# One attention and mixture-of-experts layer in one launch: the second half's token steps behind the first scores

## The edit

The token chain of the second half and the steps of IMG_B go into bank 6, side by side, and TEXT_B into banks 7 and 5, so that nothing of them lies in banks 0 to 3. The steps of the second half from "enhance" on are put behind the first half's keys and between the score steps, on all engines. POOL multiplies the text keys by the decays. The transfers of the patches and of their weights are split in two, the parameters go in three pieces, in another order, and the tables of constants (mean, spinor sum, position) are made on the chip. The decay tables are made ahead of the first half's enhance step.

```diff
-MATS = [("center", D), ("ones_mean", D), ("coord_spinor", D), ("pos", PATCHES), ("embed", D), ("spinor_sum", D),
+MATS = [("center", D), ("coord_spinor", SPINOR_AT + SPINOR), ("embed", D), ("pos", PATCHES), ("head_mask", HEADS),
         ("tok_out", D), ("qkv", 3 * D), ("attn_out", D), ("gate", EXPERTS), ("bias_v", D), ("bias_gate", EXPERTS),
-        ("block_ones", D), ("causal", LO), ("causal_hi", HI), ("position", SEQ), ("diag", BATCH * TOP),
-        ("head_mask", HEADS)]
+        ("block_ones", D), ("causal", LO), ("diag", BATCH * TOP), ("ones_mean", D), ("spinor_sum", D),
+        ("causal_hi", HI), ("position", SEQ)]
...
-EARLY_COLS = AT[MATS[EARLY][0]][0]
+EARLY_COLS = AT["tok_out"][0]
+MID_COLS = AT["attn_out"][0]
+LOADED_COLS = AT["ones_mean"][0]
+
+CODES = SPINOR_AT + SPINOR
...
+        prm = sb("prm", [128, LOADED_COLS])
+        mean_tab = sb("mean_tab", [128, 128])
+        spinor_tab = sb("spinor_tab", [CODES, 128])
+        position = sb("position", [128, SEQ])
...
-        SET_BANKS = ((4, 5, 5, 4), (6, 7, 7, 6), (1, 0, 0, 1), (AV, AV, POST_Y, POST_X))
+        SET_BANKS = ((4, 5, 5, 4), (POST_Y, AV, POST_Y, POST_Y), (1, 0, 0, 1))
...
-            if s == IMG_B and which < 2:
-                return bank(AV, SET_COLS[s], at=which * SET_COLS[s])
+            if s == IMG_B:
+                return tok_bank(1, which % 2)
             return bank(SET_BANKS[s][which], SET_COLS[s])
...
+        def tok_bank(a, which, rows=slice(0, 128)):
+
+            if a == 0:
+                return bank(which, TOK_HALF, rows)
+            return bank(POST_X, TOK_HALF, rows, at=which * TOK_HALF)
...
-            sp.dma_start(patch_w[:], w_patch).then_inc(patch_w_loaded, 16)
+            sp.dma_start(patch_w[:, 0:SPLIT, :], w_patch[:, 0:SPLIT, :]).then_inc(patch_w_loaded[0], 16)
             sp.dma_start(prm[:, 0:EARLY_COLS], params[:, 0:EARLY_COLS]).then_inc(early_params_loaded, 16)
-            sp.dma_start(patch_in[:, 1, :, :], patches[:, 1, :, :]).then_inc(patches_loaded[1], 16)
-            sp.dma_start(prm[:, EARLY_COLS:PARAM_COLS], params[:, EARLY_COLS:PARAM_COLS]).then_inc(params_loaded, 16)
+            sp.dma_start(patch_w[:, SPLIT:PATCH_CHUNKS, :], w_patch[:, SPLIT:PATCH_CHUNKS, :])\
+                .then_inc(patch_w_loaded[1], 16)
+            sp.dma_start(prm[:, EARLY_COLS:MID_COLS], params[:, EARLY_COLS:MID_COLS]).then_inc(mid_params_loaded, 16)
+            for c in range(2):
+                part = slice(c * SPLIT, (c + 1) * SPLIT)
+                sp.dma_start(patch_in[:, 1, part, :], patches[:, 1, part, :]).then_inc(patches_loaded[1][c], 16)
+            sp.dma_start(prm[:, MID_COLS:LOADED_COLS], params[:, MID_COLS:LOADED_COLS]).then_inc(params_loaded, 16)
...
             pool.wait_ge(decay_ready, 2)
             pool.wait_ge(masks_ready, 3)
             add_beta(0)
-            add_beta(1)
+            decay_keys(TEXT_A)
+            mask_copies(0)
             multiply_sums(0)
-            mask_copies(0)
+            mask_copies(1)
             multiply_sums(1)
-            mask_copies(1)
+            mask_copies(2)
             decay_keys(TEXT_B)
-            mask_copies(2)
             mask_copies(3)
             multiply_sums(2)
             mask_copies(4)
+            add_beta(1)
             mask_copies(5)
             multiply_sums(3)
             mask_copies(6)
...
-            nc.scalar.dma_start(patch_in[:, 0, :, :], patches[:, 0, :, :]).then_inc(patches_loaded[0], 16)
+            for c in range(2):
+                part = slice(c * SPLIT, (c + 1) * SPLIT)
+                nc.scalar.dma_start(patch_in[:, 0, part, :], patches[:, 0, part, :]).then_inc(patches_loaded[0][c], 16)
             nc.scalar.dma_start(set_view(h, TEXT_A), text[:, 0:BATCH // 2, :]).then_inc(text_loaded[0], 16)
...
             def q_exponent(s):
                 act.wait_ge(q_done[s], 1)
+                if s == IMG_B:
+
+                    act.wait_ge(k_done[s], 1)
                 nc.scalar.activation(dense(q_exp, s), set_bank(s, 2), ACT.Exp, bias=P("b_q"))\
                     .then_inc(q_parts_ready[s], 1)
...
-                act.wait_ge(params_loaded, 16)
-                nc.scalar.activation(decay_q[:], P("position"), ACT.Exp, scale=lam[:, 4:5]).then_inc(decay_ready, 1)
-                nc.scalar.activation(decay_k[:], P("position"), ACT.Exp, scale=lam[:, 5:6]).then_inc(decay_ready, 1)
+                act.wait_ge(position_ready, 1)
+                nc.scalar.activation(decay_q[:], position[:], ACT.Exp, scale=lam[:, 4:5]).then_inc(decay_ready, 1)
+                nc.scalar.activation(decay_k[:], position[:], ACT.Exp, scale=lam[:, 5:6]).then_inc(decay_ready, 1)
...
+            decays()
             spinor_square(0)
             manifold_bias(0)
             square_of_set(TEXT_A)
...
             rstd_of_set(TEXT_A)
-            decays()
...
             log_of_set(IMG_A)
             rstd_of_set(IMG_A)
             k_parts(TEXT_A)
-            manifold_bias(1)
             q_parts(IMG_A)
             k_parts(IMG_A)
-            tok_square(1)
+            manifold_bias(1)
             square_of_set(TEXT_B)
-            tok_rstds(1)
-            log_of_set(TEXT_B)
-            rstd_of_set(TEXT_B)
...
             copy_late(0)
+            tok_square(1)
+            log_of_set(TEXT_B)
+            rstd_of_set(TEXT_B)
+            tok_rstds(1)
+            copy_late(1)
+            den_reciprocal(0)
+            q_parts(TEXT_B)
             square_of_set(IMG_B)
-            q_parts(TEXT_B)
             log_of_set(IMG_B)
             rstd_of_set(IMG_B)
+            copy_late(2)
             k_parts(TEXT_B)
-            copy_late(1)
-            den_reciprocal(0)
+            den_reciprocal(1)
             q_parts(IMG_B)
             k_parts(IMG_B)
-            copy_late(2)
-            den_reciprocal(1)
             copy_late(3)
...
+            dve.memset(mean_tab[:], 1.0 / D).then_inc(tables_ready, 1)
+            dve.memset(spinor_tab[:], 0.0).then_inc(tables_ready, 1)
+            dve.wait_ge(tables_ready, 2)
+            dve.memset(spinor_tab[SPINOR_AT:CODES, :], 1.0).then_inc(tables_ready, 1)
+            dve.wait_ge(setup_vec, 3)
+            dve.tensor_tensor_scan(position[:], ones[:], ones[:], -1.0, ALU.mult, ALU.add).then_inc(position_ready, 1)
...
             add_positions(0)
             coordinates(0)
+            pair_masks()
+            decay_tables()
             enhance(0)
-            pair_masks()
             projection_weights()
             tok_normalize(0)
             normalize_set(TEXT_A)
             tokens_out(0)
             add_positions(1)
             coordinates(1)
-            decay_tables()
             elu_q(TEXT_A)
             normalize_set(IMG_A)
             pair_queries(TEXT_A)
             elu_k(TEXT_A)
-            enhance(1)
             elu_q(IMG_A)
             pair_queries(IMG_A)
-            decay_keys(TEXT_A)
             elu_k(IMG_A)
             decay_keys(IMG_A)
-            tok_normalize(1)
-            tokens_out(1)
-            normalize_set(TEXT_B)
+            enhance(1)
...
             dve.wait_ge(v_zeroed, 3)
             projection_bias()
             add_value_bias(0)
+            mask(0)
             running_sums(0)
             running_sums(1)
-            mask(0)
-            normalize_set(IMG_B)
             add_value_bias(1)
+            tok_normalize(1)
+            normalize_set(TEXT_B)
+            mask(1)
+            tokens_out(1)
             running_sums(2)
             running_sums(3)
-            mask(1)
-            elu_q(TEXT_B)
             divide(0)
             add_value_bias(2)
+            elu_q(TEXT_B)
+            normalize_set(IMG_B)
+            mask(2)
             pair_queries(TEXT_B)
-            elu_k(TEXT_B)
-            mask(2)
-            elu_q(IMG_B)
             divide(1)
             add_value_bias(3)
+            elu_k(TEXT_B)
+            elu_q(IMG_B)
+            mask(3)
             pair_queries(IMG_B)
             elu_k(IMG_B)
-            mask(3)
             decay_keys(IMG_B)
...
-            mean = P("ones_mean")
+            mean = mean_tab[:]
...
-                pe.wait_ge(patches_loaded[a], 16)
                 for c in range(first, end):
+                    if c % SPLIT == 0:
+                        pe.wait_ge(patches_loaded[a][c // SPLIT], 16)
+                        pe.wait_ge(patch_w_loaded[c // SPLIT], 16)
                     last = mm(tok_bank(a, 0), patch_w[:, c, :], patch_in[:, a, c, :], start=(c == 0),
                               stop=(c == PATCH_CHUNKS - 1))
...
-                mm(tok_bank(a, 1), P("coord_spinor"), x_tok[:, a, :], start=True, stop=True)\
+                mm(tok_bank(a, 1, slice(0, CODES)), P("coord_spinor"), x_tok[:, a, :], start=True, stop=True)\
...
-                mm(tok_bank(a, 0), P("embed"), coord_spin[:, a, :], start=True, stop=True)
-                mm(tok_bank(a, 1), P("spinor_sum"), coord_spin[:, a, :], start=True, stop=True)\
```

(86 more changed lines are left out.)

## The computation

```python
x = patches @ W_patch + b_patch + pos_embed            # 8 x 49 tokens of 768 values
coords, spinor = x @ W_coord + b_coord, x @ W_spinor + b_spinor
x_enh = (coords @ W_embed + b_embed) * sum(spinor ** 2) + x
h = concat([layernorm(x_enh) * gamma + beta @ W_out + b_out, txt], axis=1)   # 8 x 177 x 128
q, k, v = split(layernorm(h) @ W_qkv + b_qkv)          # 8 heads of 16
q, k = (elu(q) + 1) / 4 * lam ** idx, (elu(k) + 1) * lam ** -idx
out = num / den        # causal sums over q k v and over q k
h = h + layernorm(out @ W_out + b_out) * ln_g + ln_b
# pooled gate, the two best of eight experts for each batch entry
h = h + sum(gate * gelu(gelu(x @ w1 + b1) @ w2 + b2))
```

## The kernel as it stood

| what | value |
|---|---|
| time, median of three (lowest to highest) | 123.34 us (123.27 to 123.41) |
| the profiled execution: its time, its span | 122.99 us, 121.1 us |
| granted clock of PE, share of full speed | 0.997 |
| busy: PE, DVE, ACT, POOL | 106.1, 67.6, 76.4, 44.2 us |
| parameters loaded in two transfers | 351.5 KB and 645.0 KB |

### Profiler output for the unedited kernel

One profiled execution on the slowest core, in us unless ns is written; L12 is line 12 of the kernel. 1 busy time (PEld: TensorE's weight loads), 2 busy tenths in 40 slices (PEclk: granted clock), 3 DMA queues, 4 the chain that ended last, 5 costly groups with the idle time before them and its releaser, 6 DMA issues.

```text
span 121.1 us, 2472 instructions
## 1 busy us (share of the span) xinstructions
PE 106.1 (88%) x842; PEld 82.5 (68%) x842; DVE 67.6 (56%) x209; ACT 76.4 (63%) x185; POOL 44.2 (37%) x58
## 2 busy tenths in 40 slices
PE   5976899686999989996998978988899999999990
PEld 5964666534666665664565546667799999999980
DVE  5022566977498998587555985759464151112121
ACT  2102579855997537647674569954996777667730
POOL 2003006004935957070403079284640995100000
PEclk9999999999999999999999999999999999999998
DMA  3995989500000000000000000000000010010000
GB/s 70 390 411 168 315 381 479 218 0 5 0 5 5 0 0 0 5 0 0 5 0 0 0 0 3 8 0 0 0 30 0 30 35 0 30 33 0 30 30 30
DMA packets 3083, 8.22 MB, mean 68 GB/s; under 512 B 256, under 2 KB 2304, under 8 KB 2944
## 3 DMA queue, kind: packets, MB, share of 16 engines
q1 hardware_dynamic: 1872, 6.96, 15.0%
q10 hardware_dynamic: 1200, 1.13, 2.9%
HBM read 7.36 MB, written 0.72 MB: 67 GB/s over the span
## 4 chain that ended last, share of the span: by engine, by line
PE 56%; ACT 18%; DVE 11%; DMA 5%; issue 4%; POOL 4%; DVEq 0%
PE ps L1083 56%; DMA patch_in<-patches 5%; DVE q_pair L801 2%; ACT hid_slots L632 2%; DVE score_bias L902 2%; ACT qk_sum L621 1%; POOL s_all L418 1%; DVE score_neg_max L898 1%; POOL s_all L420 1%; ACT L686 1%; ACT L678 1%; DVE k_seq L808 1%; POOL k_dec L395 1%; ACT q_seq L504 1%; ACT sq L611 1%
## 5 line engine op out<-in xcount | busy, mean ns | idle before, releaser
L455 POOL COPY w_slots<-expert_w 128x1029 f32 x8 | 8.5, 1094 | 10.0 <-issue 5.6
L1083 PE MATMUL ps<-hid_slots,w_slots 128*128 128x177 f32 x64 | 11.1, 315 | 0.9 <-ACT hid_slots L632 0.9
L418 POOL TENSOR_SCALAR_AFFINE_SELECT s_all<-s_all 128x256 f32<-128x256 f32 x16 | 7.0, 459 | 12.3 <-ACT s_all L580 12.3
L1083 PEld LDWEIGHTS ps<-hid_slots,w_slots 128*128 128x128 f32 x64 | 9.9, 190 | 2.0 <-issue 1.1
L1083 PE MATMUL ps<-sq,prm 128*128 128x354 f32 (+2 forms) x24 | 9.9, 495 | 1.3 <-ACT sq L607 0.7
L632 ACT ACTIVATE hid_slots<-ps,w_slots 128x177 f32<-128x177 f32 x32 | 10.4, 418 | 1.0 <-PE ps L1083 1.0
L1083 PE MATMUL ps<-k_sum,w_slots 128*128 128x177 f32 x64 | 10.8, 315 | 0.0
L1047 DVE SCALAR_TENSOR_TENSOR rden<-eo_slots,gate_all,acc_sb 128x177 f32<-128x177 f32 x8 | 3.9, 485 | 11.4 <-ACT eo_slots L693 11.4
L1083 PE MATMUL ps<-q_pair,k_dec 32*128 32x98 f32 (+1 forms) x128 | 8.6, 380 | 1.8 <-ACT sq L599 1.2
L1083 PEld LDWEIGHTS ps<-k_sum,w_slots 128*128 128x128 f32 x64 | 9.9, 190 | 0.3
L580 ACT ACTIVATE s_all<-ps 128x904 f32<-128x904 f32 x8 | 7.4, 922 | 4.1 <-PE ps L1083 4.1
(11 more groups left out here) (142 smaller groups left out, 245.6 us busy)
## 6 DMA issues: line engine op xcount, KB each, us to landing
expert_w<-experts SPq DMA_DIRECT2D x1, 4116.0 KB, 12.4
out<-rden SPq DMA_DIRECT2D x8, 88.5 KB, 1.7
prm<-params SPq DMA_DIRECT2D x1, 645.0 KB, 8.7
patch_in<-patches ACTq DMA_DIRECT2D x1, 588.0 KB, 5.6
patch_in<-patches SPq DMA_DIRECT2D x1, 588.0 KB, 7.2
h<-text ACTq DMA_DIRECT2D x2, 256.0 KB, 10.0
patch_w<-w_patch SPq DMA_DIRECT2D x1, 384.0 KB, 5.4
prm<-params SPq DMA_DIRECT2D x1, 351.5 KB, 6.1
```

The lines of the kernel that those rows point to most:

```text
L418: nc.gpsimd.affine_select(low[:, j], low[:, j], [[0, 2], [1, LO]], ALU.is_ge, 0.0, base=0, channel_multiplier=-1).then_inc(late_masked, 1)
L455: nc.gpsimd.tensor_copy(w_fix[u % 8], expert_w[:, bass.ds(e, 1), :].rearrange("p a n -> p (a n)"))\
L1083: return nc.tensor.matmul(*args, **kw)
```

## Measured

Slower: a run takes 0.77% more time than it did.

The changed kernel takes 124.12 us (median), the kernel before beside it 123.06 us. The ratio is 1.0077, with a 95% interval of 1.0049 to 1.0105: slower by 0.8%. The ratios here leave out disturbed, slow executions, of the changed kernel one in fourteen (125.33 us), while its median counts it. The profiled execution took 123.72 us, with a span of 121.7 us (before 122.99 and 121.1).

What follows compares the result with a forecast made beforehand. Bounds: PE's wait for patches, the first half's last key, then busy DVE and ACT up to entry 4's scores. First scores 4.8 us earlier, less 2.6 work and 0.6 waits, gave 1.6 us: 121.7 us, range 119.8 to 123.5.

Steps and rivals of the forecast that it cites:

- the lead of the first scores: Start of entry 0's scores, 28.89 us before: halved transfers and the shorter key path together bring them some 4.8 us earlier.
- a charge of 3.2 us: Between first scores and entry 4's: second-half steps moved among score steps cost 2.6 us of work and 0.6 of new waits.
- 0.8 us credited for halved transfers: At the first embedding on PE: half of it runs under the load, at most 1.1 us won, 0.8 counted.
- 4.0 us credited for the shorter key path: Before the first half's last key: DVE loses two enhance steps and the text decay; the scores follow 4.0 us earlier.
- the text decay: In front of the first half's last key: POOL makes this step meanwhile, taking 0.69 us off DVE.
- the decay tables would give nothing: Ahead of the first half's keys: early tables win nothing, since the pair product at 21.47 us waits for ACT's layer norm.
- nothing charged: Behind entry 4's scores: these start 1.6 us earlier than 44.95 us, and what follows moves with them.
- The strongest way to a slower kernel: Token chain between score steps, alternating in one bank, delays second-half keys past 45.8 us: about 124.2 us; slower had chance 0.12.

## Looking back

### Why the prediction was wrong

The forecast was 121.7 us, 1.6 below the time before; the kernel went to 124.12, slower by 0.8% beside its own runs of before. The direction was wrong and the time lies outside the range.

**The main cause.** The first scores (of entry 0) come 2.97 us earlier, 25.92 for 28.89 us, but mostly because PE's products for the second half were put behind them, and hardly because PE waits less. From the first half's token projection to the fifth scores (of entry 4), which need the second half's keys, PE works 25.09 us before and 25.00 after, and idles 3.17 and 3.71 us. Ahead of the first scores it works 2.32 us less and idles only 0.52 us less. The work comes back behind them: between the third scores and the fifth stand now TEXT_B's key product, IMG_B's variance and IMG_B's query and key products, so that this stretch takes 10.04 us instead of 7.68, of which PE's own work makes 2.21. Between the first and the third PE works as long as before and idles 0.91 us more, in a wait of 1.19 us for the second half's token normalization. The fifth scores start 0.32 us later than before.

**The step that failed.** The forecast took the lead of the first scores as time won, 4.8 us, and set against it a charge of 3.2 us counted on DVE and ACT. The lead was 2.97, and the charge came to 3.29. PE was left out of the account, though behind the first scores it was the fullest engine (13.41 of 14.00 us from 29 to 43 us, DVE 11.71, ACT 10.51): a product put behind them adds its whole length there. By these counts no order of the same steps could win more than PE's 3.17 us of idle time on this way.

**What shows it, and how far.** From the third scores to the fifth 7.68 us passed in all three traces with the old order, whatever banks, transfers or text keys, and 9.63 to 10.05 in the eight with the new one, all at full clock; PE idled 0.30 to 0.47 us there in all eleven. With the second half's tokens out 4 us sooner the stretch was 10.05. With TEXT_B's query product 2.35 us sooner and 1.15 us less work for ACT it was 9.85. With one wait of DVE for ACT's rstd taken away, and no work, PE's wait for the token normalization fell by 0.38 us and the fifth scores came 0.37 us sooner. That the order costs as much in the whole time no run shows: with the old order and the new banks the clock fell, and the kernel took 125.73 us. Not tried was IMG_B's variance product and TEXT_B's key product ahead of the third scores, in PE's wait of 1.19 us.

**The start: 0.8 us credited for halved transfers.** This term was mis-sized too. PE's wait for data ahead of the first embedding was 0.50 us in the profile before, so its start had no more to win. The halved transfers ended the wait, but PE was still at its warm-up products: the embedding started at 6.39 us instead of 6.55, and the first half's token projection at 16.56 instead of 16.69, so 0.13 us came of it. The warm-ups took 4.82 us in the profile before and 5.32 after; each of them takes 0.50 us at first and 0.31 later, and the change came at 4.3 us in the one and at 5.2 in the other. In the ten profiles of kernels with this start of halved transfers and tables made on the chip the embedding started between 5.96 and 7.17, each time right behind the warm-ups. With this start alone put into the kernel before the time was 1.0035 of before (0.9997 to 1.0074): that it costs something is likely but not shown.

**The first scores: 4.0 us credited for the shorter key path.** The last decayed key was to be done at 24.8 us instead of 26.16, with the scores right behind it. The scores did follow at once, but the key was done at 25.78. Of the steps taken off DVE in front of it the text decay paid nothing: POOL's 1.23 us ran beside the pair product of 392 columns, which took 1.36 us instead of 0.57. With the text keys back on DVE the pair product was 0.57 again and the first scores came 0.20 us sooner. That the decay tables would give nothing held: the pair product of the text started at 21.55 us, 21.47 before. The Trainium skill, page "GPSIMD Engine Reference", section "1. Specifications", says that GpSimd shares its SBUF interfaces with VectorE and contends with DVE instructions that have two SBUF inputs; the trace agrees, 1.36 us for 0.57.

**The charge: 3.2 us given back, 2.6 of work and 0.6 of waits.** The sum came out, 3.29 us between first and fifth scores, but by luck. It was counted on DVE and ACT; DVE's own work there grew by 1.44 us and its idle time by 1.85, so DVE wasn't what filled the stretch. On PE the 3.29 us are 2.23 of work and 1.06 of idle time.

**Behind the fifth scores: nothing charged.** 0.29 us more were lost up to the sixth (5.39 for 5.10), with PE's work the same (4.92 and 4.91). The two running sums of entries 4 and 5 took 1.34 us beside POOL's masks, 0.93 before; the division stands behind them, and PE waited 0.21 us for it before its next attention product.

**The other side.** The strongest way to a slower kernel was put as the token chain delaying the second half's keys past 45.8 us, with 124.2 us. The time met it by chance: the fifth scores started at 45.27, and the token chain was not what delayed them; when it ended 4 us sooner they came no earlier.

**What stays open.** The profiled executions are 0.73 us apart (123.72 and 122.99), the medians 1.06. The order's share in the trace is about 0.7 us, the 0.6 us by which the trace ends later and the 0.13 that the start gained. In four of the fourteen executions of the changed kernel PE's granted clock was 0.972 or 0.986 on average; the median of the other ten is 123.88 us, 0.82 above before. So drops of the clock may hold some 0.2 us of the difference, an estimate from these times. With filler products in PE's waits the clock stayed whole in all ten executions, and the ratio was 1.0072 (1.0035 to 1.0109), which neither shows this nor excludes it. What the new start costs in the median is known only as 0 to 0.7%. With the token chain early and fillers the ratio was 1.0036, with the query product early as well 1.0007; their traces have no gain to go with it, and their intervals overlap or touch the changed kernel's.

### What to carry to other kernels

An earlier start of a stage pays only as far as it takes idle time from the engine that is fullest behind it. Choose two points that both kernels pass, and compare that engine's work and idle time between them before crediting a lead: work that is only put behind the first point comes back with its whole length. When steps are put between others, count the waits that then fall to that engine, beside the work. Before a transfer is cut, look at what its first user does when the data comes: here it was busy with warm-ups.

### What the runs showed that was not expected

PE's granted clock fell to 0.50, the lower of its levels (1.2 of 2.4 GHz), around waits of 1.46 to 1.88 us in the middle of the kernel. With the masks put first it ran at 0.50 from 32.6 to 36.0 us; with the token chain ahead and no fillers through 25 to 31 us. Half of PE's work in these stretches, 3.40 and 5.33 us, is an estimate of what the drop cost: 1.7 and 2.7 us. The changed kernel's own wait of 1.61 us was not followed by a drop in its profile, so the wait alone doesn't decide it. The Trainium skill, page "TensorE: Matmul & The Clock Gate", section "What's actually happening", says that the throttled state is the default and activity releases it; the trace of the changed kernel agrees in that its second to thirteenth warm-up products took 0.50 us each and the last six 0.31.

An earlier start can be turned into a later one by this. With the first embedding at 5.96 to 6.20 us the granted clock was 0.57 to 0.61 on average from 11 to 15 us, and the second embedding started at 15.10 to 15.40; with the first at 6.32 to 6.39 the clock stayed whole and the second started at 14.30 to 14.33. PE's work from 8 to 11 us was 1.72 us in all of these traces, so that its amount there doesn't tell in which execution the clock falls.
